# Two edge walks of a graph-attention kernel: node values spread three batches ahead, merges moved behind the logits, and a smaller DMA scratch

## The edit

The nodes are spread three batches ahead and not two, with `ST` in three buffers. In a round both halves of `scale` come first, then `logits` of the batch after next, then both merges. On TensorE in walk one the spreading follows both sums of the round. `SW` has three buffers in walk two, and `ST` of walk two moves out of the shared space `rings`. The loops are cut one place earlier around the four stretches of single slots. The scratch for dynamic DMA is given as 8192. The same edits come in both walks where only one is shown.

```diff
@@ -123,11 +123,11 @@
     seats = [BLOCK * k + SEAT for k in range(KT)]
-    turning = {1} | {c for n in seats for c in (n - 2, n + ALONE + 1)}
+    turning = {1} | {c for n in seats for c in (n - 3, n + ALONE + 1)}
     cuts = [first] + sorted(c for c in turning if first < c < last) + [last]
         whole = (hi - lo) // unroll
-        if whole > 1 and lo >= 1 and not any(n - 2 < hi and lo < n + ALONE + 1 for n in seats):
+        if whole > 1 and lo >= 1 and not any(n - 3 < hi and lo < n + ALONE + 1 for n in seats):
             with eng.Fori(0, whole) as i:
@@ -734,7 +734,7 @@
         DR = sb(tag + "DR", [P, 2, CHUNK, B * P], BF16)
-        ST = sb(tag + "ST", [P, 2, B, P], BF16)
+        ST = sb(tag + "ST", [P, 3, B, P], BF16)
@@ -905,7 +905,7 @@
                         for i in range(3):
-                            last = pe.matmul(PS[:, 6 + r % 2, b * 2 * H:(b + 1) * 2 * H], ST[:, r % 2, b, :],
+                            last = pe.matmul(PS[:, 6 + r % 2, b * 2 * H:(b + 1) * 2 * H], ST[:, r % 3, b, :],
                                              parts[:, i, bass.ds(at, 1), :].rearrange("p a b -> p (a b)"), start=i == 0, stop=i == 2)
@@ -929,13 +929,10 @@
             def step(b):
                 n, r = b.n, b.slot(RING)
-                t, mine = tiles_of(pe, b.back(-2)), steps_of(b)
-                seats = seats_of(b, 3)
-                for at, step_ in list(zip(seats, mine))[:len(mine) // 2]:
+                for at, step_ in zip(seats_of(b, 3), steps_of(b)):
                     sum_up(n, r, at, *step_)
-                spread_nodes(b.back(-2), t)
-                for at, step_ in list(zip(seats, mine))[len(mine) // 2:]:
-                    sum_up(n, r, at, *step_)
+                if b.among(NB - 3):
+                    spread_nodes(b.back(-3))
             pe.wait_ge(flag_ready, 1)
             with pe.If(pe.value_load(wide[0:1, 0:1], min_val=0, max_val=1) > 0):
@@ -948,11 +945,10 @@
             pe.wait_ge(parts_ready, 1)
-            spread_nodes(At(None, RING, 0))
-            spread_nodes(At(None, RING, 1))
+            for n in range(3):
+                spread_nodes(At(None, RING, n))
             for b in places(pe, 0, NB - 3, RING):
                 step(b)
-            spread_nodes(At(None, RING, NB - 1))
             for n in range(NB - 3, NB):
@@ -968,9 +964,9 @@
                 dve.wait_ge(row_in[u], b_.round(2 * CHUNK) * 16 + 16)
-                if not b_.fixed or b_.base > 1:
-                    dve.wait_ge(spread, b_.n - 1)
-                dve.tensor_scalar(ST[:, b_.slot(2), :, :].rearrange("p b e -> p (b e)"), DR[:, u, v, :], lanes[:, 0:1], None, ALU.is_equal).then_inc(st_ready, 1)
+                if not b_.fixed or b_.base > 2:
+                    dve.wait_ge(spread, b_.n - 2)
+                dve.tensor_scalar(ST[:, b_.slot(3), :, :].rearrange("p b e -> p (b e)"), DR[:, u, v, :], lanes[:, 0:1], None, ALU.is_equal).then_inc(st_ready, 1)
@@ -1032,19 +1028,20 @@
             def step(b, hots=True, more=True):
                 n, r, q = b.n, b.slot(RING), b.round(RING)
                 scale(n + 1, (r + 1) % RING, 0)
+                scale(n + 1, (r + 1) % RING, 1)
+
+                def between(i):
+                    if i == 0 and b.among(NB - 4):
+                        turned_hot(b.back(-4))
+                    if i in (1, 2) and hots:
+                        one_hot(n + 4, (r + 4) % RING, i - 1)
+
+                if more:
+                    logits(n + 2, (r + 2) % RING, q + (r + 2) // RING, between)
                 if not isinstance(n, int) or n > 0:
                     merge(seats_of(b.back(1), 3)[-1], *steps_of(b.back(1))[-1])
-                scale(n + 1, (r + 1) % RING, 1)
                 for at, step_ in list(zip(seats_of(b, 3), steps_of(b)))[:-1]:
                     merge(at, *step_)
-                def between(i):
-                    if i == 0 and b.among(NB - 3):
-                        turned_hot(b.back(-3))
-                    if i in (1, 2) and hots:
-                        one_hot(n + 4, (r + 4) % RING, i - 1)
-
-                if more:
-                    logits(n + 2, (r + 2) % RING, q + (r + 2) // RING, between)
             bound_ = Chain(dve, bound_own)
             bound_.link(dve.tensor_copy(exta[:, :], PS[:, 7, 0:2 * H]))
@@ -1107,11 +1104,11 @@
             dve.tensor_copy(parts[:, 2, :, :], rest[:, :, :]).then_inc(parts_ready, 1)
-            turned_hot(At(None, RING, 0))
-            turned_hot(At(None, RING, 1))
+            for n in range(3):
+                turned_hot(At(None, RING, n))
             dve.wait_ge(self_ready, 1)
             scale_own(0, FIRST_OWN)
-            logits(0, 0, 0, lambda i: turned_hot(At(None, RING, 2)) if i == 0 else None)
+            logits(0, 0, 0, lambda i: turned_hot(At(None, RING, 3)) if i == 0 else None)
             scale_own(FIRST_OWN, FIRST_OWN + 2)
@@ -1166,11 +1163,11 @@
         G = place("w1_G", [P, RING, B, ROW2])
-        SW = place("w1_SW", [P, 2, B, P])
+        SW = place("w1_SW", [P, 3, B, P])
         DR = sb("w1_DR", [P, 2, CHUNK, B * P], BF16)
         idx = sb("w1_idx", [P, RING, B], I32)
-        ST = place("w1_ST", [P, 2, B, P // 2]).bitcast(BF16)
+        ST = sb("w1_ST", [P, 3, B, P], BF16)
         q = place("w1_q", [P, 2, QK])
@@ -1700,7 +1697,7 @@
                 for b in (2 * j, 2 * j + 1):
-                    last = dve.tensor_scalar(SW[:, r % 2, b, :], iota_row[:, :], DST[:, bass.ds(n * B + b, 1)],
+                    last = dve.tensor_scalar(SW[:, r % 3, b, :], iota_row[:, :], DST[:, bass.ds(n * B + b, 1)],
                                              PW[:, r, b, :], ALU.is_equal, ALU.mult)
@@ -1714,14 +1711,14 @@
             def step(b, more=True):
                 n, r = b.n, b.slot(RING)
                 scale(n + 1, (r + 1) % RING, 0)
+                scale(n + 1, (r + 1) % RING, 1)
+                if more:
+                    logits(n + 2, (r + 2) % RING, b.back(-2).round(RING),
+                           lambda c: turned_hot(b.back(-4)) if c == 0 and b.among(NB - 4) else None)
                 if not b.fixed or n > 0:
                     merge(seats_of(b.back(1), len(SUMS))[-1], *steps_of(b.back(1))[-1])
-                scale(n + 1, (r + 1) % RING, 1)
                 for at, step_ in list(zip(seats_of(b, len(SUMS)), steps_of(b)))[:-1]:
                     merge(at, *step_)
-                if more:
-                    logits(n + 2, (r + 2) % RING, b.back(-2).round(RING),
-                           lambda c: turned_hot(b.back(-3)) if c == 0 and b.among(NB - 3) else None)
             def prepare(m):
                 if m == 0:
@@ -2547,7 +2544,7 @@
-    nc = bacc.Bacc("TRN2", target_bir_lowering=False, num_devices=1)
+    nc = bacc.Bacc("TRN2", target_bir_lowering=False, num_devices=1, dynamic_dma_scratch_size=8192)
     arrays = laid_out(inputs)
```

More of the change, by code:

```diff
@@ L1034, in step @@
                 scale(n + 1, (r + 1) % RING, 0)
-                if not isinstance(n, int) or n > 0:
-                    merge(seats_of(b.back(1), 3)[-1], *steps_of(b.back(1))[-1])
                 scale(n + 1, (r + 1) % RING, 1)
-                for at, step_ in list(zip(seats_of(b, 3), steps_of(b)))[:-1]:
-                    merge(at, *step_)
                 def between(i):
-                    if i == 0 and b.among(NB - 3):
-                        turned_hot(b.back(-3))
+                    if i == 0 and b.among(NB - 4):
+                        turned_hot(b.back(-4))
                     if i in (1, 2) and hots:
@@ L1047, in step @@
                     logits(n + 2, (r + 2) % RING, q + (r + 2) // RING, between)
+                if not isinstance(n, int) or n > 0:
+                    merge(seats_of(b.back(1), 3)[-1], *steps_of(b.back(1))[-1])
+                for at, step_ in list(zip(seats_of(b, 3), steps_of(b)))[:-1]:
+                    merge(at, *step_)
             bound_ = Chain(dve, bound_own)
@@ L1508, in spread_nodes @@
                         for i in range(3):
-                            last = pe.matmul(PS[:, 6 + r % 2, b * 2:(b + 1) * 2], ST[:, r % 2, b, :],
+                            last = pe.matmul(PS[:, 6 + r % 2, b * 2:(b + 1) * 2], ST[:, r % 3, b, :],
                                              parts[:, i, bass.ds(at, 1), :].rearrange("p a b -> p (a b)"), start=i == 0, stop=i == 2)
@@ L1517, in sum_up @@
                 for b in slots:
-                    last = pe.matmul(PS[:, SUMS[at], 0:W], SW[:, r % 2, b, :], G[:, r, b, 1:1 + W], start=b == slots[0], stop=b == slots[-1])
+                    last = pe.matmul(PS[:, SUMS[at], 0:W], SW[:, r % 3, b, :], G[:, r, b, 1:1 + W], start=b == slots[0], stop=b == slots[-1])
                 last.then_inc(summed, 1)
@@ L1522, in step @@
                 n, r = b.n, b.slot(RING)
-                t, mine = tiles_of(pe, b.back(-2)), steps_of(b)
+                t, mine = tiles_of(pe, b.back(-3)) if b.among(NB - 3) else None, steps_of(b)
                 seats = seats_of(b, len(SUMS))
@@ L1526, in step @@
```

(5 more changed lines are left out.)

## The program it belongs to

```python
def _gat_conv(x, edge_index, W, att_src, att_dst, bias, heads, out_ch, concat):
    src, dst = edge_index with one loop per node added    # edge_index: 106,250 edges, sorted by dst
    h = (x @ W).reshape(n, heads, out_ch)
    a_src = jnp.sum(h * att_src[None], axis=-1)
    a_dst = jnp.sum(h * att_dst[None], axis=-1)
    e = jax.nn.leaky_relu(a_src[src] + a_dst[dst], 0.2)
    m = segment_max(e, dst)
    p = jnp.exp(e - m[dst])
    alpha = p / segment_sum(p, dst)[dst]
    return segment_sum(h[src] * alpha[..., None], dst) + bias

h = elu(_gat_conv(layernorm(x) * w + b, ..., heads=8, out_ch=64, concat=True))    # walk one
h = _gat_conv(h, ..., heads=1, out_ch=256, concat=False)                          # walk two
x = x + h + linear_attention(layernorm(x))
x = x + mixture_of_experts(layernorm(x))         # 8 experts, capacity 977
# 6250 nodes of 256 features, float32
```

## The kernel as it stood

| | us |
|---|---|
| median of 3 runs | 3100.53 (3100.52 to 3100.78) |
| profiled execution, its own time | 3100.56 |
| its span in the trace | 3098.8 |
| busy: PE / PEld / DVE / ACT / POOL | 2634.4 / 1973.7 / 2273.2 / 1179.9 / 1826.9 |
| mean granted TensorE clock | 0.912 of full speed |
| gathers, bytes read from HBM | 1760, 463.94 MB |

### Profiler output for the unedited kernel

The page is one execution under the profiler, slowest core; times in us unless marked ns, Lnnn a source line. Parts: engine busy times, 40 slices in busy tenths (PEclk is TensorE's granted clock), DMA queues, the critical chain, the costliest instruction groups (busy, mean ns, idle before and its releaser), DMA issues. The chain is left out here.

```text
span 3098.8 us, 66180 instructions
## 1 busy us (share of the span) xinstructions
PE 2634.4 (85%) x14765; PEld 1973.7 (64%) x14766; DVE 2273.2 (73%) x6866; ACT 1179.9 (38%) x4644; POOL 1826.9 (59%) x1892
## 2 busy tenths in 40 slices
PE   7788999899899989895888787777878875999998
PEld 6566777667676767684666565655656555666675
DVE  6799988988898889875677565677767875345354
ACT  5554544444444444341222121333333123343432
POOL 0267777777777777206777777777777745112111
PEclk9889999999999999997999897888888865999999
DMA  6478777777877778215666756544444444211310
GB/s 204 157 212 235 237 235 236 234 235 234 235 234 234 234 236 235 85 57 150 187 182 174 220 154 191 157 135 131 129 127 131 137 118 149 87 51 60 98 60 10
DMA packets 230811, 512.05 MB, mean 165 GB/s; under 512 B 49248, under 2 KB 116043, under 8 KB 230610
## 3 DMA queue, kind: packets, MB, share of 16 engines
q0 software_dynamic: 118128, 361.70, 40.8%
q1 hardware_dynamic: 97958, 134.64, 13.7%
q10 hardware_dynamic: 14524, 13.40, 1.3%
HBM read 463.94 MB, written 49.57 MB: 166 GB/s over the span
## 5 line engine op out<-in xcount | busy, mean ns | idle before, releaser
L1331 POOL DMA_INDIRECT weights<-table,w_idx x880 | 843.9, 959 | 401.9 <-issue 246.3
L814 POOL DMA_INDIRECT w_G<-table,w_idx x880 | 857.8, 975 | 325.0 <-issue 231.4
L927 PE MATMUL PS<-w_G,w_S 128*128 128x260 f32 x3520 | 896.9, 400 | 71.6 <-DVE ACC L1019 34.4
L927 PEld LDWEIGHTS PS<-w_G,w_S 128*128 128x128 f32 x3520 | 647.8, 194 | 245.5 <-DVE ACC L1019 75.8
L1518 PE MATMUL PS<-weights 128*128 128x257 f32 x1760 | 566.4, 459 | 68.5 <-issue 32.5
L1007 DVE TENSOR_TENSOR w_G<-w_G,PS 128x512 f32<-128x512 f32 x660 | 431.8, 682 | 58.2 <-ACT PS L837 56.6
L1518 PEld LDWEIGHTS PS<-weights 128*128 128x128 f32 x1760 | 362.8, 226 | 168.2 <-issue 74.2
L850 ACT ACTIVATE w_G<-w_G 128x64 f32<-128x64 f32 x1760 | 444.0, 334 | 0.2
L1353 ACT ACTIVATE w_PW<-w_Z 128x4 f32<-128x4 f32 x220 | 45.2, 205 | 792.2 <-DVE w_Z L1697 792.2
L1019 DVE TENSOR_TENSOR ACC<-ACC,PS 128x520 f32 x464 | 319.3, 688 | 9.7 <-PE PS L927 6.9
L2463 POOL DMA_INDIRECT out<-Oe,who x64 | 71.3, 1113 | 395.1 <-DVEq L2508 392.6
(11 more groups left out here) (322 smaller groups left out, 3207.9 us busy)
## 6 DMA issues: line engine op xcount, KB each, us to landing
w_DR<-rows SPq DMA_DIRECT2D x146, 384.0 KB, 5.0
weights<-in_L_ffn_w SPq DMA_DIRECT2D x16, 1024.0 KB, 7.7
w_G<-table,w_idx POOLq DMA_INDIRECT x880
weights<-table,w_idx POOLq DMA_INDIRECT x880
table<-ACC SPq DMA_DIRECT2D x49, 260.0 KB, 2.0
xbuf<-XR SPq DMA_DIRECT2D x8, 1040.0 KB, 9.1
XR<-xbuf SPq DMA_DIRECT2D x7, 1040.0 KB, 5.2
table<-row ACTq DMA_DIRECT2D x49, 129.0 KB, 2.0
```

Source lines behind the costliest of these rows:

```text
L814: pool.indirect_dma_start(G[:, r, b, :], None, table, IndexOn(ap=idx[:, r, b:b + 1], axis=0)).then_inc(fetched[r], 16)
L927: last = pe.matmul(PS[:, 2 * at + a, 0:W // layer.banks], lhsT, rhs, start=b == slots[0], stop=b == slots[-1])
L1331: pool.indirect_dma_start(G[:, r, b, :], None, table, IndexOn(ap=idx[:, r, b:b + 1], axis=0)).then_inc(fetched[r], 16)
```

## Forecast, written ahead of the run

The prediction took GpSimd's one-after-another issue of gathers to bound both walks. From 3100.5 us it took off 4 us of recovered waits and added 2 us of new costs, near 3098.5 us, range 3084 to 3112.

## Measured

Slower: a run takes 4.5% more time than it did.

| | before | after |
|---|---|---|
| median, us | 3100.56 (8 runs) | 3241.45 (8 runs) |
| lowest to highest, us | 3096.4 to 3103.15 | 3239.71 to 3242.02 |
| ratio, 95% interval | | 1.0454 (1.0442 to 1.0465) |
| span of the profiled execution, us | 3098.8 | 3241.5 |
| mean granted TensorE clock | 0.912 | 0.906 |

What follows compares the result with a forecast made beforehand.

Steps and rivals of the forecast that it cites:

- In both walks the end is set by GpSimd, which issues the gathers one after another.: Both walks: 880 gathers each, at 1.275 us (1122 us) and 1.259 us (1108 us), take about all the time.
- VectorE (1006 of 1120 us) and TensorE (996) have room in walk one, and more in walk two.: Both walks: VectorE and TensorE, busy 1006 and 996 of 1120 us in walk one, can take the moved work.
- the late merges, with the added spreading and one-hot: Each walk: third spreading and one-hot before the first sums, two 0.7 us merges after the last logits; about 1 us.
- the last sum of a round waits longer, and the row buffer of the ring of six comes free up to one round (5 us) later.: Both walks: with both merges after the logits, a round's last sum and its row buffer's release come up to 5 us later.
- So at most about 7 us can be won back there, perhaps 4: GpSimd's real waits in walk one: 2.8 us for sums and 4.6 us for staged indices; nothing left over in walk two.
- The smaller DMA scratch I take to hold the gathers in flight still.: Dynamic DMA scratch for the gathers: the smaller size is assumed still enough for those in flight; no time is charged.
- The way to be slower: Later-freed buffer or smaller scratch holds GpSimd 0.1 us in each of 440 rounds, 3144 us; slower by over 0.2%: 0.19.

## Afterwards

### Why the prediction was wrong

The main cause first: moving both merges behind the logits laid open the register loads of their tile numbers on VectorE. In walk one that made VectorE's round (its work for one batch) 5.43 us where it was 4.69 us; four gathers need 5.03 to 5.1 us, so the pace passed from GpSimd to VectorE, and walk one grew by 103.6 us. With each tile number loaded twice the round became 6.71 us, 0.64 us for each load added. With the order kept and the loads moved ahead of the logits, walk one took 1142.0 us against 1144.5 before, and 111.5 of the 141 us came back (3129.95 us). With nothing but the new order in walk one, on the kernel before, the time was 3224.99 us. Walk two grew by 43 us, 31 of it in the queries stage; there too the order is the cause, since with the old order put back in both walks and all else kept the kernel took 3101.61 us, but there the loads alone don't explain it (below).

- *"In both walks the end is set by GpSimd, which issues the gathers one after another."* Right for the kernel before, in walk one: 236 gathers in 300 us is 1.27 us each, and where VectorE's round was brought back under four of them (4.69 us, loads ahead of the logits), the gathers ran at 237 in 300 us again. In walk two GpSimd never waited over 0.3 us either, but VectorE was nearly as slow (next step).
- *"VectorE (1006 of 1120 us) and TensorE (996) have room in walk one, and more in walk two."* This is the step that failed. The room was read from busy time over a whole walk. The round itself had 5.08 - 4.69 = 0.39 us to spare in walk one. In the queries stage it had next to none: there a pair of rounds took 9.9 us of VectorE before (5.7 and 4.2 us) against some 10.1 us for eight gathers, and three stops of 3.3 us each ahead of a scale, put down to issue, used up that little. And what the change put on VectorE was no work but idle time, which busy time can't show: +0.60 and +0.33 us, less the 0.27 us wait for the exponential that went away, 0.66 of the 0.74 us that the round grew. The prediction treated moving an instruction in the order as free but for when its result is ready: it put the late merges, with the added spreading and one-hot, at about 1 us a walk, once, and at nothing a round, where walk one grew by 104 us and walk two by 43.
- *"the last sum of a round waits longer, and the row buffer of the ring of six comes free up to one round (5 us) later."* Harmless in walk one: with the order kept and the loads covered, it took 1142.0 us against 1144.5. In walk two no run shows it harmless.
- *"So at most about 7 us can be won back there, perhaps 4"*, against some 2 us for the third spreading and the late merges. With the old order put back and the rest of the change kept, the ratio is 0.9991 (0.9981 to 1.0000), a gain of 0 to 6 us, and walk one took the same 1144.5 us.
- *"The smaller DMA scratch I take to hold the gathers in flight still."* Borne out by the same run, which has the 8 KB scratch.
- *The way to be slower* named the late buffer or the scratch at 0.1 us a round, 3144 us. The direction is the one that came, but the mechanism was another and its 44 us a third of the 141.

The Trainium skill, "Perfetto Trace Analysis", section "DVE / Act Engine Instruction", says that a sequencer which has pushed an instruction to the wait queue is ready for the next one. The trace before agrees: the loads at 1003.2 and 1004.2 us ran while two scales (1.28 us) and the merge behind them (0.69 us) were executing. In these traces a load was hidden only as far as the operations just ahead of it lasted. After the change the last of them was a 0.17 us operation on 32 elements, and 0.60 us stood open.

What stays open is how the 43 us of walk two divide. Loading ahead of the logits gave back about 9 of them; loading apart, so that both loads stand behind a scale pair as before the change, gave no more (3131.46 us). In that last trace the waits of one merge for the merge right ahead of it, which the old order hid beneath a scale, add up to 23.6 us in the queries stage against 2.8 us before; no run took them away alone, so that they cost some 21 us is argued and not shown.

### What to carry to other kernels

Before moving an instruction in an engine's order, list what its queue must do for it (a register load from SBUF, an assertion, a wait for its own predecessor), and see which long instruction covers that now and which will. Read the room of an engine from the length of its round when it doesn't wait, not from its share of busy time: 90% busy was 0.39 us a round here, and 72% in the queries stage (351.3 of 489.5 us) was nearly nothing. If the order must change, load the register earlier, behind the longest instructions of the round: behind 1.88 us of scales in walk one that took the whole loss away, behind 1.12 us in walk two it left most of it.

### What the runs showed of the hardware that was not expected

- A tile number loaded into a register of VectorE costs its queue about 0.64 us (doubling the loads added 0.63 and 0.65 us), though the load instruction itself is recorded at 0.306 us and counts as no busy time at all. Behind 1.28 us of scales no gap shows; behind a 0.17 us operation it shows 0.60 us; behind a scale pair of 0.60 us it still shows 0.29 to 0.47 us.
- A merge directly behind another waits 0.21 us for it even when its register is ready (loads ahead of the logits, both walks); before, with a scale between them, no gap showed in walk one.
- The releaser put beside such a gap misleads: "issue", TensorE's sum and the merge's own predecessor were all named for gaps that grew by the same 0.64 us with one more load.
